# A decoder layer on eight cores: VectorE's intermediates of the rotation and of the softmax's normalisation in PSUM instead of SBUF

**Profile.** How to read it: one execution, slowest core, us unless ns; L and a number is a source line. 1 busy time by engine, 2 the same in 40 slices (tenths; PEclk the granted TensorE clock), 3 DMA queues, 4 the chain that set the end, 5 groups by cost and what they waited for, 6 DMA issues and landing times. The chain is left out here.

```text
span 326.4 us, 4849 instructions; the slowest of 8 cores (318.7 to 326.4 us)
## 1 busy us (share of the span) xinstructions
PE 255.0 (78%) x1898; PEld 208.3 (64%) x1898; DVE 184.3 (56%) x311; ACT 113.2 (35%) x201; POOL 151.6 (46%) x79
## 2 busy tenths in 40 slices
PE   5399827698489849999983658987757998959896
PEld 5399826586377537678983647755534655848674
DVE  4828935346969724425720323569794553799831
ACT  1452212046056432422453204444643474111010
POOL 2584741345945320005086934425271898347030
PEclk9879978589969989999998776977995899998999
DMA  7980465887443530058145556655565000300002
GB/s 183 331 289 27 149 165 181 198 203 218 138 139 106 150 131 1 4 193 259 37 126 145 177 193 205 168 161 146 157 191 192 16 1 0 131 0 0 2 17 112
DMA packets 18374, 42.75 MB, mean 131 GB/s; under 512 B 3312, under 2 KB 8880, under 8 KB 18352
## 3 DMA queue, kind: packets, MB, share of 16 engines
q1 hardware_dynamic: 17776, 41.40, 42.8%
q10 hardware_dynamic: 576, 1.05, 0.9%
HBM read 36.08 MB, written 6.29 MB: 130 GB/s over the span
## 5 line engine op out<-in xcount | busy, mean ns | idle before, releaser
L331 POOL TENSOR_TENSOR w_lo<-w_raw,w_hi 128x1024 fp32r<-128x1024 f32 x44 | 105.4, 2408 | 128.3 <-ACT w_hi L519 128.3
L792 DVE TENSOR_REDUCE mx<-acc 128x2 f32<-128x512 f32 (+1 forms) x64 | 39.1, 618 | 70.6 <-PE acc L978 35.4
L978 PE MATMUL acc<-kst,qst 96*128 96x256 f32 (+1 forms) x128 | 34.8, 345 | 30.2 <-DMA qst<-parts 21.9
L519 ACT ACTIVATE w_hi<-w_raw 128x1024 fp32r<-128x1024 f32 x44 | 45.2, 1049 | 13.7 <-DMA w_raw<-in_chunks 10.5
L978 PEld LDWEIGHTS acc<-kst,qst 96*128 96x128 f32 x128 | 26.7, 228 | 35.4 <-DMA qst<-parts 24.9
L870 PE MATMUL acc<-ht_hi,w_hi 128*128 128x256 f32 x144 | 46.9, 326 | 1.1 <-POOL w_lo L331 1.1
L871 PE MATMUL acc<-ht_hi,w_lo 128*128 128x256 f32 x144 | 44.0, 305 | 0.0
L872 PE MATMUL acc<-ht_lo,w_hi 128*128 128x256 f32 x144 | 43.7, 303 | 0.0
L1007 PE MATMUL acc<-qst,kst 97*128 97x512 f32 (+1 forms) x64 | 30.4, 479 | 12.3 <-DMA qst<-mneg 11.5
L870 PE MATMUL acc<-w_hi,on_hi 128*128 128x512 f32 x80 | 33.2, 414 | 1.5 <-DVE on_lo L670 1.5
L870 PEld LDWEIGHTS acc<-ht_hi,w_hi 128*128 128x128 f32 x144 | 31.5, 219 | 1.5 <-issue 1.3
(11 more groups left out here) (142 smaller groups left out, 460.4 us busy)
## 6 DMA issues: line engine op xcount, KB each, us to landing
w_raw<-in_chunks SPq DMA_DIRECT2D x44, 512.0 KB, 5.8
parts<-part SPq DMA_DIRECT2D x40, 128.0 KB
qst<-parts SPq DMA_DIRECT2D x16, 256.0 KB, 3.6
qst<-parts SPq DMA_DIRECT2D x16, 128.0 KB, 3.7
xres<-in_x SPq DMA_DIRECT2D x4, 256.0 KB, 4.8
kst<-parts SPq DMA_DIRECT2D x4, 256.0 KB, 3.4
c_raw_lo<-in_ctx SPq DMA_DIRECT2D x2, 512.0 KB, 6.9
out_x<-xres ACTq DMA_DIRECT2D x4, 256.0 KB, 2.0
```

The costliest lines, as they stand in the source:

```text
L331: tensor_tensor(lo, raw_place(c), hi.bitcast(FP32), ALU.subtract).then_inc(lo_split[PLACE[c]], 1)
L519: return nc.scalar.activation(dst, src, ACT.Copy)
L792: nc.vector.reduce_max(mx[n % 2][:, qt * G + 2 * hp:qt * G + 2 * hp + 2], mbank[r % 2][:, :, 0:nk], AX.X)\
L978: last = nc.tensor.matmul(mbank[r % 2][:, h, 0:nk], qst[n % STACKS][0:ROWS, 2 * hp + h, qt * P:(qt + 1) * P], kst[0:ROWS, u, 0:nk], start= ...
```

**Timings so far.**

| what | value |
|---|---|
| median of 3 runs | 325.77 us |
| the profiled execution: time, taken as its span | 326.4 us (core 2, the slowest of 318.7 to 326.4 us) |
| PE, DVE, ACT, POOL busy | 255.0 (78%), 184.3 (56%), 113.2 (35%), 151.6 us (46%) |
| mean granted TensorE clock of core 2 | 0.890 |
| chain that ended last, by engine | PE 17%, DVE 11%, DMA 10%, ACT 3%, issue 3%, POOL 3% |
| rotation's sum, L684, x10 | 10.4 us, mean 1038 ns |
| low part of the normalised output, L818, x16 | 15.0 us, mean 940 ns |
| POOL's low parts of weights, L331, x44 | 105.4 us, mean 2408 ns |
| in 55 to 140 us: PE waits at L993 (transpose of the maxima) for DVE's maximum, L792 | 6.8 us in 3, longest 5.2 us |

**Reference program.**

```
for each batch element, x is 256 x 1024, ctx is 256 x 1024:
x = x + SelfAttention(layernorm(x))        # 32 query heads, 8 kv heads, head size 32, causal, rotary:
    rope(x) = concat(x1*cos - x2*sin, x2*cos + x1*sin)     # x1, x2: halves of a head's 32 columns
    out = softmax(q k^T / sqrt(32)) v ; out @ Wo
x = x + CrossAttention(layernorm(x), ctx)  # same heads, biases, no mask, no rotation
x = x + FP8Linear(layernorm(x))            # activations quantised in blocks of 128
```

**Change tried.** The shifted half of the rotation goes to the upper half of the bank that holds the projected tile, and is multiplied by the sine table there; the bank is given back after the rotation's sum, not after its first two operations. In the normalisation `of` goes: the product of the sum and its first reciprocal is written over the sums in `dbank`, the normalised output over PV in `obank`. ACT and DVE read the normalised output there, and PE waits for `on_lo` of two units before, not for `norm_done`, before it writes PV to the bank again.

```diff
-        of = sb("of", [P, 2, T], FP32)
-        rope_s = sb("rope_s", [P, T], FP32)
@@ ScalarE, high part of the normalised output
-                        nc.scalar.activation(on[0][:, u, :], of[:, u % 2, :], ACT.Copy).then_inc(on_hi, 1)
+                        nc.scalar.activation(on[0][:, u, :], obank[u % 2], ACT.Copy).then_inc(on_hi, 1)
@@ VectorE, rotation
-                nc.vector.stream_shuffle(rope_s[:, :], bank(name)[:, 0:T], [(i + HD // 2) % HD for i in range(HD)])
-                nc.vector.tensor_tensor(rope_c[:, :], bank(name)[:, 0:T], cos_sb[:, :], ALU.mult)\
-                    .then_inc(acc_out[BANK[name]], 1)
+                nc.vector.stream_shuffle(bank(name)[:, T:2 * T], bank(name)[:, 0:T], [(i + HD // 2) % HD for i in range(HD)])
+                link(nc.vector.tensor_tensor(rope_c[:, :], bank(name)[:, 0:T], cos_sb[:, :], ALU.mult))
 
             def tile_rotate2(name):
-                wait_drained(dve, name)
-                link(nc.vector.tensor_tensor(rope_s[:, :], rope_s[:, :], sin_sb[:, :], ALU.mult))
-                nc.vector.tensor_tensor(rope_c[:, :], rope_c[:, :], rope_s[:, :], ALU.add).then_inc(rotated, 1)
+                shifted = bank(name)[:, T:2 * T]
+                link(nc.vector.tensor_tensor(shifted, shifted, sin_sb[:, :], ALU.mult))
+                nc.vector.tensor_tensor(rope_c[:, :], rope_c[:, :], shifted, ALU.add).then_inc(rotated, 1)
+                dve.wait_ge(rotated, TILE[name] + 1)
+                dve.sem_inc(acc_out[BANK[name]], 1)
@@ VectorE, normalisation
-                        n, o = unit_of(attn, k[0]), of[:, k[0] % 2, :]
+                        n = unit_of(attn, k[0])
                         dve.wait_ge(den_ready, n + 1)
-
-                        at_least(dve, on_lo, n - 1)
-                        link(nc.vector.tensor_tensor(o, dbank[n % 2], rden[:, :], ALU.mult))
+                        link(nc.vector.tensor_tensor(dbank[n % 2], dbank[n % 2], rden[:, :], ALU.mult))
-                        o = of[:, k[0] % 2, :]
+                        o = dbank[k[0] % 2]
                         link(nc.vector.scalar_tensor_tensor(rden[:, :], o, 2.0, rden[:, :], ALU.subtract, ALU.mult))
-                        o = of[:, k[0] % 2, :]
-                        nc.vector.scalar_tensor_tensor(o, obank[k[0] % 2], -1.0, rden[:, :], ALU.mult, ALU.mult)\
+                        o = obank[k[0] % 2]
+                        nc.vector.scalar_tensor_tensor(o, o, -1.0, rden[:, :], ALU.mult, ALU.mult)\
                             .then_inc(norm_done, 1)
-                        nc.vector.tensor_tensor(on[1][:, u, :], of[:, u % 2, :], on[0][:, u, :].bitcast(FP32),
+                        nc.vector.tensor_tensor(on[1][:, u, :], obank[u % 2], on[0][:, u, :].bitcast(FP32),
                                                 ALU.subtract).then_inc(on_lo, 1)
@@ TensorE, PV and sums
-                at_least(pe, norm_done, n - 1)
+                at_least(pe, on_lo, n - 1)
```

**Effect.** The edit saved 3.1% of the run time.

The changed kernel takes 315.41 us (median of 4 runs, 315.02 to 317.43), the kernel before 326.13 us in the same comparison. The ratio is 0.969, with a 95% interval of 0.959 to 0.978. In a second comparison the ratio was 0.963 (0.955 to 0.971). Some executions of every kernel take 1.5 to 4% longer than its others, the longest with a lower granted clock on one die; the medians in this document are of all executions, the ratios and their intervals leave those out.

What follows compares the result with a forecast made beforehand. No engine was taken to bound the kernel throughout; in the attention stages a ring of PE, ACT, DVE and small DMAs did, with late DVE holding PE back. 325.8 - 6.5 - 3 = 316.3, taken as 317 us, range 309 to 324.

Steps and rivals of the forecast that it cites:

- the mechanism that the prediction gave: DVE operations with two SBUF inputs are stretched in bursts when POOL splits weights; sine product 1690 ns, refinement 948, against 423.
- About 35 us less DVE time, most of it hidden: Rotation and normalisation: 12.7 us from sine products, 8.4 from refinements, more from sum and low part; most of it hidden.
- A PSUM output could cost 0.4 us in each of 52 results: Rotation (20) and normalisation (32): about 21 us new DVE time, kernel near 331 us; slower by over 1% given 0.05.
- The rotated tile's bank that is held about 1 us longer: Rotation: the bank is given back about 1 us later; counted as a small added part.
- the later release of the PV bank: PV waits for the low part of two units before, said to be long done; counted as small.
- 6.5 us from three refinements on the path that ended last: Normalisation: refinements of 2.64, 2.54 and 2.62 us, at 0.42 us each, give back 6.5 us.
- some of the 6.5 us would turn into waits for DMAs: Path that ends last: part of the refinements' gain becomes DMA waits, so 317 us is taken instead of 316.3.
- 3 us from the first attention, half of 6.2 being swallowed by later waits: First attention: a 7.0 us sine product and sum shrinks by 6.2 us; DMA and weight-chunk waits swallow about half.
- a sum of 316.3 us: Whole kernel: 325.8 us less 6.5 from the refinements and 3 from the first attention.

Runs made afterwards that it cites:

- the repeat: The whole change measured once more, with no edit, against the kernel before on the same chip: 317.74 us against 329.18, ratio 0.963.

**Why the sum came right and its split did not.**

**The main cause.** DVE operations with two SBUF inputs stood still while POOL worked on SBUF; this is the mechanism that the prediction gave, with POOL's splitting of the weights behind it. On the slowest core a 128x256 sine product that takes 0.42 us alone took up to 4.57 us, and ended 0.3 us after a POOL operation of 4.56 us. With one PSUM operand the operations took 0.42 to 0.43 us beside a running POOL, DVE's busy time fell from 184.3 to 149.4 us, PE's waits for DVE from 19.6 to 9.9 us on the mean of the cores, and the time from 326.13 to 315.41 us. What shows it to be the cause is the pair of kernels in which POOL's subtractions for the low parts of weights and context were cut to 8 columns, with TensorE taking the high parts in their place: 309.99 us with the intermediates in SBUF, where the sine product took 425 ns, and 310.63 us with them in PSUM. The Trainium skill, "SBUF — State Buffer", section "Summary: rules for kernel authors", says that when DVE has two SBUF inputs and the operation of GpSimd (POOL) reads SBUF, the one issued second is blocked until the first has finished. The trace agrees: the refinement that began 0.04 us after POOL's subtraction of 2.39 us took 2.63 us. POOL's long operations here all read SBUF and write it too, so no run shows that it is the reading.

**About 35 us less DVE time, most of it hidden.** Nearly right: 34.9 us on the slowest cores, 30.8 us on the mean of the eight, of which about 10 us reached the time.

**A PSUM output could cost 0.4 us in each of 52 results.** This was the case against the change, and it did not come about: products of 423 and 424 ns went to 430 and 432 ns when their output moved to PSUM, and the shuffle from 454 to 429. The price put on it, a kernel of near 331 us, did not follow from its own terms: 316.3 us and the 21 us of new DVE time are 337, and how much of the 21 would be hidden was not said. The rotated tile's bank that is held about 1 us longer, and the later release of the PV bank, cost nothing that shows: with POOL's work cut, the kernels with and without them were 0.2% apart, 310.63 and 309.99 us.

**6.5 us from three refinements on the path that ended last.** This term was about twice too large. It read the chain of one core and took each stretch off at full size. With the refinement alone in PSUM the kernel gained 0.7%, about 2.3 us, and with all of the normalisation 1.0%, about 3.4 us. In the whole change the time from the first residual addition to the first after the second attention fell from 125.3 to 121.9 us on the mean of the cores, 3.4 us: PE's waits for DVE there fell from 4.9 to 0.2 us and its waits for DMAs rose from 16.3 to 19.7, so the transfers stood right behind. With POOL's work cut that stretch still took 120.8 us in the kernel before and 119.6 in the changed one, so less than 6 us was there to gain in it. That some of the 6.5 us would turn into waits for DMAs had been said, but counted at under 1 us.

**3 us from the first attention, half of 6.2 being swallowed by later waits.** Also mis-sized, the other way: the first residual addition came 8.3 us earlier (150.0 to 141.7 us, the cores' medians), and 8.1 in the repeat. Nothing was swallowed there on the mean: up to that addition PE's waits for DVE fell from 9.9 to 4.7 us, and its waits for DMAs did not rise but fell, from 20.2 to 17.6. The prediction counted one stretched sine product and sum at 82.7 us (the POOL operation beside that sine product split the context, not weights) and left out the rest of the rotations, those ahead of the first maximum too, where a sum that takes 0.43 us took 2.51 us at 25.88 us. Over all ten rotations the sine product and the sum were stretched by 17.9 us on the mean of the cores.

**The two errors cancelled by luck** into a sum of 316.3 us: 6.5 and 3 us were forecast, and the two stretches gave 3.4 and 8.2 us on the mean of the cores. There is also something that no term stood for: the parts do not quite add. The rotation alone gave 0.7% and the normalisation alone 1.0%, together 1.8%, but both at once gave 3.1 and 3.7% in two comparisons. The slowest core makes this look large; on the mean of the eight cores, over the executions behind these ratios, the parts gave 4.1 and 4.6 us and the whole 11.4. In the single profiled executions no gap is clear of the noise: 5.8 and 5.4 us for the parts against 12.2 and 10.7 for the whole, where the mean of the cores varies by about 1 us from one execution to the next. The trace shows one reason why a part alone can give less. With the rotation alone the operations left in SBUF met POOL more often: refinement and low part were stretched by 3.6 us in the first attention, where the kernel before has 0.3. Half of the rotation's gain by the end of that stage (4.0 of 8.3 us) was missing. That this accounts for the difference was not shown, and at the far ends of the intervals part of it goes away.

One share stays open: the mean granted clock of the dies was 0.905 and 0.901 before and 0.917 and 0.914 after. Of the 12.2 us by which the cores' mean span fell, 9.5 us are PE's waits, for all engines and DMAs together (65.5 to 56.0). PE's busy time, for the same 1898 matmuls, fell by 2.5 us (252.5 to 250.0), which is about the share that the higher clock can have had directly; why the clock was higher was not tested.

**What to carry to other kernels.**

When the mean of a short DVE operation with two SBUF inputs is well above that of its like with one input in PSUM, look for POOL operations that end just before the long ones; if they are there, put one operand into a free half of a PSUM bank, for all such operations at once, since those left behind can take over the collisions. Do not take the stretches on one core's chain off at full size: look, stage by stage, at what waits next (here DMAs in the second attention, nothing in the first). To learn what such a move can bring at most, cut the other engine's work and measure both versions: here 309.99 us was the bound and 315.41 what the move reached.

**What had not been expected of the hardware.**

- The cost falls nearly all on DVE here: it lost 34.9 us, while POOL's 128x1024 subtraction took 2408 ns on average before and 2406 ns after. POOL is held too when it comes second or at the same moment, but only for a short operation's length: with its subtraction cut to 8 columns it took 202 ns, and up to 483 ns where it met a DVE operation with two SBUF inputs at its start.
- DVE reads and writes PSUM in one operation at nearly the speed of SBUF: 430 to 432 ns for 128x256 fp32, where the same products with their output in SBUF took 423 and 424.
- The part's low half (`part<-rope_c,part`, two SBUF inputs, left as it was) rose from 419 to 696 ns between the slowest cores of the two kernels, and from 504 to 718 ns on the mean of the cores, since DVE now reaches it more often inside POOL's bursts. It is what is left of the contention in the rotation.
